# Four small transformer layers: layer 0's gate products moved beside the values' projection and behind the output product

## The diff under test

- Layer 0's gate g1 is computed behind the values' projection (bank 6), copied out by ScalarE (`gate_a`), and multiplied into `w_out0` by GpSimd. The products between sums and values are gone.
- The second norm's shift and scale and the gate g2 are computed behind the attention's output product; `w_down0` is made on VectorE after the second modulation. Two of the four up biases follow the turn, and the residual's and bias's products into the down sum stand behind the up products.
- The conditions of layers 1 and 2, and c itself, are computed ahead of layer 1's turn, with 64 columns instead of 128; `w_out1` is made on VectorE.
- The first condition products take 128 columns instead of 1 and no longer wait for `ones`; the zeroing of `v_pad` and of `ones` on GpSimd waits for the first normalised x. `gate0a` moves into the load of k0, q0, v0.
- Fillers: start 9 (was 8), after layer 0's first norm's turn 2 (was 3), and others fewer as the diff shows.

```diff
--- before.py
+++ after.py
@@ -31,8 +31,8 @@
 LOADS = [
     (("shift0a", D), ("scale0a", D)),
-    (("k0", D), ("q0", D), ("v0", D)),
-    (("gate0a", D), ("gate0m", D), ("shift0m", D), ("scale0m", D)),
+    (("k0", D), ("q0", D), ("v0", D), ("gate0a", D)),
+    (("gate0m", D), ("shift0m", D), ("scale0m", D)),
     (("o0", D), ("up0", F)),
     (("down0", F),),
     (("cond1", 2 * D), ("q1", D), ("k1", D), ("v1", D), ("o1", D)),
@@ -64,11 +64,11 @@
-IDLE = {("norm", 0, "a"): 1, ("norm", 0, "m"): 0, ("norm", 1, "a"): 3, ("norm", 1, "s"): 5, ("norm", 2, "a"): 0,
-        ("norm", 2, "m"): 0, ("norm", 3, "a"): 0, ("norm", 3, "m"): 3, ("modulate", 0, "a"): 3,
-        ("modulate", 0, "m"): 1, ("modulate", 1, "s"): 2, ("modulate", 2, "a"): 2, ("modulate", 2, "m"): 1,
-        ("modulate", 3, "m"): 0, "scores": 0, "sums": 0,
-        "context": 1, "start": 8}
+IDLE = {("norm", 0, "a"): 0, ("norm", 0, "m"): 0, ("norm", 1, "a"): 0, ("norm", 1, "s"): 4, ("norm", 2, "a"): 0,
+        ("norm", 2, "m"): 0, ("norm", 3, "a"): 0, ("norm", 3, "m"): 3, ("modulate", 0, "a"): 2,
+        ("modulate", 1, "s"): 2, ("modulate", 2, "a"): 2, ("modulate", 2, "m"): 1,
+        ("modulate", 3, "m"): 0, "context": 1, "start": 9}
+WIDE = 64
 def columns(items):
...
@@ -295,20 +295,21 @@
             pool.wait_ge(half_made, 1)
             root("0a")
+            nc.gpsimd.memset(eps_col[:, :], EPS).then_inc(eps_made, 1)
+            pool.wait_ge(xhat_ready, 1)
             nc.gpsimd.memset(v_pad[:, :, :, :], 0.0).then_inc(v_zeroed, 1)
             nc.gpsimd.memset(ones[:, :], 1.0).then_inc(ones_made, 1)
-            nc.gpsimd.memset(eps_col[:, :], EPS).then_inc(eps_made, 1)
             pool.wait_ge(vec_loaded, 16)
             nc.gpsimd.tensor_tensor(bias_o1[:, :], vcol("c"), vcol("bo1"), ALU.mult).then_inc(bias_o1_ready, 1)
-            pool.wait_ge(c_wide_ready, 1)
-            wait_weights(pool, "o1")
-            nc.gpsimd.tensor_tensor(w_out1[:, :], wcol("o1"), c_wide[:, :], ALU.mult).then_inc(gated_ready, 1)
+            pool.wait_ge(gate_copied, 1)
+            wait_weights(pool, "o0")
+            nc.gpsimd.tensor_tensor(w_out0[:, :], wcol("o0"), gate_a[:, :], ALU.mult).then_inc(w_out0_ready, 1)
+            root("1a")
             pool.wait_ge(cnd_ready, 1)
             modulation("1s", 0, 1, "gs1", "bs1")
             modulation("2a", 3, 2, "g2a", "b2a")
-            root("1a")
             root("1s")
             pool.wait_ge(cnd_ready, 2)
             modulation("2m", 5, 4, "g2m", "b2m")
@@ -347,6 +348,8 @@
                 dst = v_pad[:, :, :, :].rearrange("p r i c -> p r (i c)")
                 dst = bass.AP(dst.tensor, dst.offset, [dst.ap[0], [NI * STRIP, NR], [STRIP + HD, NI], [1, HD]])
                 nc.scalar.activation(dst, bank(6).rearrange("p (r i d) -> p r i d", r=NR, i=NI), ACT.Copy).then_inc(v_ready, 1)
+                if a == 0:
+                    nc.scalar.activation(gate_a[:, :], bank(6, at=D), ACT.Copy).then_inc(gate_copied, 1)
                 if layer == 3:
                     act.wait_ge(mask_ready, 1)
                 for g in range(NR):
@@ -460,6 +463,8 @@
                     dve.wait_ge(stats_read, norm_no(which))
                     if which in ACT_ROOTS:
                         nc.vector.bn_aggr(mv[:, :], bn[:, :]).then_inc(var_ready, 1)
+                        if which == "0m":
+                            link(modulation("0m", 6, 2))
                         dve.wait_ge(std_ready, ACT_ROOTS.index(which) + 1)
                     else:
                         link(nc.vector.bn_aggr(mv[:, :], bn[:, :]))
@@ -520,46 +525,41 @@
                     dve.wait_ge(scores_done, NR * a + g + 1)
                     nc.vector.tensor_reduce(neg_max[:, g * NI:(g + 1) * NI], bank(g, BANK).rearrange("p (i k) -> p i k", i=NI),
                                             AX.X, ALU.max, negate=True).then_inc(max_ready, 1)
-                if layer == 0:
-                    gate_weights()
                 if layer == 2:
                     fold("2m", "up2")
                     fold("3a", "q3")
                 dve.wait_ge(inv_ready, a + 1)
                 dve.wait_ge(values_done, a + 1)
                 nc.vector.tensor_tensor(att[:, :], bank(1), inv_sums[:, :], ALU.mult).then_inc(att_ready, 1)
-                if layer == 0:
-                    dve.wait_ge(cond_done, 2)
-                    n = NORMS.index("0m")
-                    nc.vector.tensor_tensor(mod_b[:, n:n + 1], bank(3, 1, 0), vcol("bshift0m"), ALU.add)
-                    nc.vector.tensor_scalar(mod_a[:, n:n + 1], bank(3, 1, 1), vcol("bscale0m"), 1.0, ALU.add, ALU.add)\
-                        .then_inc(cond_read, 1)
+            def gate_bias():
+                dve.wait_ge(gate_m_done, 1)
+                nc.vector.scalar_tensor_tensor(diag_down0[:, :], ident, vcol("bdown0"), bank(5), ALU.mult, ALU.mult)
             def gate_weights():
-                dve.wait_ge(gates_done, 1)
-                wait_weights(dve, "o0")
-                nc.vector.tensor_tensor(w_out0[:, :], wcol("o0"), bank(0), ALU.mult).then_inc(gated_ready, 1)
-                nc.vector.tensor_copy(c_wide[:, :], bank(0, at=2 * D)).then_inc(c_wide_ready, 1)
-                nc.vector.scalar_tensor_tensor(diag_down0[:, :], ident, vcol("bdown0"), bank(0, at=D), ALU.mult, ALU.mult)
                 wait_weights(dve, "down0")
                 nc.vector.tensor_tensor(w_down0[:, :, :], w[:, WCOL["down0"]].rearrange("p (c d) -> p c d", c=FC),
-                                        bank(0, at=D).rearrange("p (o d) -> p o d", o=1).broadcast_to([128, FC, D]), ALU.mult)\
-                    .then_inc(gated_ready, 1)
+                                        bank(5).rearrange("p (o d) -> p o d", o=1).broadcast_to([128, FC, D]), ALU.mult)\
+                    .then_inc(w_down0_ready, 1)
+            def modulation(which, b, done):
+                dve.wait_ge(cond_done, done)
+                n = NORMS.index(which)
+                nc.vector.tensor_tensor(mod_b[:, n:n + 1], bank(b, 1, 0), vcol(f"bshift{which}"), ALU.add)
+                return nc.vector.tensor_scalar(mod_a[:, n:n + 1], bank(b, 1, D), vcol(f"bscale{which}"), 1.0, ALU.add, ALU.add)
             dve.wait_ge(x_loaded, 16)
             normalise("0a", x[:, :], x[:, :], 0)
             dve.wait_ge(vec_loaded, 16)
-            dve.wait_ge(cond_done, 1)
-            nc.vector.tensor_tensor(mod_b[:, 0:1], bank(0, 1, 0), vcol("bshift0a"), ALU.add)
-            link(nc.vector.tensor_scalar(mod_a[:, 0:1], bank(0, 1, 1), vcol("bscale0a"), 1.0, ALU.add, ALU.add))
+            link(modulation("0a", 0, 1))
             modulate("0a")
             attention(0)
             normalise_sum("out", 0, "0m")
+            gate_bias()
             modulate("0m")
-            dve.wait_ge(cond_done, 3)
-            conditions(bank(6, BANK).rearrange("p (n t) -> p n t", t=T)[:, :, 0], "bcond1", 0, 4).then_inc(cnd_ready, 1)
+            gate_weights()
             dve.wait_ge(mask_loaded, 16)
             link(nc.vector.tensor_scalar(mask_bias[:, :], mask_i[:, :], 0.0, MASKED, ALU.is_equal, ALU.mult))
@@ -568,13 +568,16 @@
             normalise_sum("down", 0, "1a")
             modulate("1a")
+            dve.wait_ge(cond_done, 4)
+            conditions(bank(6, 4 * WIDE).rearrange("p (n t) -> p n t", t=WIDE)[:, :, 0], "bcond1", 0, 4).then_inc(cnd_ready, 1)
+            wait_weights(dve, "o1")
+            nc.vector.tensor_tensor(w_out1[:, :], wcol("o1"), bank(6, at=4 * WIDE), ALU.mult).then_inc(w_out1_ready, 1)
             dve.wait_ge(lin_done, 1)
             link(nc.vector.tensor_reduce(neg_max_k[:, :], bank(0), AX.X, ALU.max, negate=True))
             nc.vector.tensor_scalar(diag_max_k[:, :], ident, neg_max_k[:, :], None, ALU.mult).then_inc(max_k_ready, 1)
             dve.wait_ge(lin_done, 2)
             link(nc.vector.tensor_reduce(neg_max_q[:, :, 0], bank(1).rearrange("p (h d) -> p h d", d=HD), AX.X, ALU.max, negate=True))
             nc.vector.tensor_copy(neg_max_wide[:, :, :], neg_max_q[:, :, :].broadcast_to([T, H, HD])).then_inc(max_q_ready, 1)
-            fold("2a", "q2")
             dve.wait_ge(lin_done, 6)
             link(nc.vector.reciprocal(k_inv[:, :], bank(0, 1)), (lin_done, 7))
             nc.vector.scalar_tensor_tensor(context[:, :], bank(6), k_inv[:, :], const_of("blocks"), ALU.mult, ALU.mult)\
@@ -584,8 +587,9 @@
             link(nc.vector.tensor_tensor(y[:, :].rearrange("p (h d) -> p h d", d=HD), bank(5).rearrange("p (h d) -> p h d", d=HD),
                                          q_inv[:, :, :].broadcast_to([T, H, HD]), ALU.mult))
             normalise("1s", y[:, :], y[:, :], 0)
-            dve.wait_ge(cond_done, 4)
-            conditions(bank(0, BANK).rearrange("p (n t) -> p n t", t=T)[:, :, 0], "bcond2m", 4, 4).then_inc(cnd_ready, 1)
+            dve.wait_ge(cond_done, 5)
+            conditions(bank(0, 4 * WIDE).rearrange("p (n t) -> p n t", t=WIDE)[:, :, 0], "bcond2m", 4, 4).then_inc(cnd_ready, 1)
```

(69 more changed lines are left out.)

## The computation

```python
def _L0_cond_ref(x, c, wq, wk, wv, wo, w1, b1, w2, b2, wc, bc):
    cond = silu(c) @ wc.T + bc
    sh1, sc1, g1, sh2, sc2, g2 = jnp.split(cond, 6, axis=-1)   # each [B, 1, D]
    h = _ln(x) * (1.0 + sc1) + sh1
    x = x + g1 * _gqa_attn(h, wq, wk, wv, wo)
    h = _ln(x) * (1.0 + sc2) + sh2
    x = x + g2 * _mlp(h, w1, b1, w2, b2)      # gelu(h @ w1.T + b1) @ w2.T + b2
    return x

def _L1_cond_ref(x, emb, gate_msa, ...):      # linear attention; emb = gate_msa = c
    xn = layer_norm(x, norm_g, norm_b)
    q, k, v = (xn @ W + b for ...)            # q = softmax over features, k = softmax over tokens
    ctx = jnp.einsum('bnhd,bnhl->bhdl', k, v)
    y = jnp.einsum('bnhd,bhdl->bnhl', q, ctx).reshape(B, T, D)
    scale, shift = jnp.split(silu(emb) @ emb_W + emb_b, 2, axis=-1)
    h = layer_norm(y, sn_g, sn_b) * (1.0 + scale) + shift
    h = silu(h) @ out_W + out_b
    return x + gate_msa * h
# layer 2: layer norms modulated by shift and scale from c, attention, gelu MLP (512)
# layer 3: RMS norms modulated from silu(c), masked attention, gated silu MLP (512)
```

## Baseline

| | us |
|---|---|
| median of 3 runs | 68.35 (68.18 to 69.36) |
| the profiled execution | 68.3 |
| its span on the slowest core (core 4) | 66.5 |
| spans of the 8 cores | 64.2 to 66.5 |
| PE busy | 60.3 (91%) |
| PEld / ACT / DVE / POOL busy | 45.6 / 31.3 / 27.3 / 9.1 |
| granted TensorE clock, all cores | 1.00 |

### Profiler output for the unedited kernel

The page is one execution under the profiler, slowest core; times in us unless marked ns, Lnnn a source line. Parts: engine busy times, 40 slices in busy tenths (PEclk is TensorE's granted clock), DMA queues, the critical chain, the costliest instruction groups (busy, mean ns, idle before and its releaser), DMA issues.

```text
span 66.5 us, 1384 instructions; the slowest of 8 cores (64.2 to 66.5 us)
## 1 busy us (share of the span) xinstructions
PE 60.3 (91%) x550; PEld 45.6 (69%) x554; DVE 27.3 (41%) x79; ACT 31.3 (47%) x74; POOL 9.1 (14%) x32
## 2 busy tenths in 40 slices
PE   5966999999999996999999899999997999998960
PEld 2306493979898946893677388899865395885940
DVE  0043459802844235564232994133024980104520
ACT  3483032662076481550392448357694258760610
POOL 3244000000204430003770000000030000020000
PEclk9999999999999999999999999999999999999999
DMA  0895699999950000000000000000000000000001
GB/s 0 99 199 155 138 204 238 303 283 321 320 209 10 0 0 0 0 10 5 0 0 0 0 0 5 10 0 0 0 0 0 0 0 10 0 0 0 0 0 39
DMA packets 2342, 4.25 MB, mean 64 GB/s; under 512 B 416, under 2 KB 1184, under 8 KB 2336
## 3 DMA queue, kind: packets, MB, share of 16 engines
q1 hardware_dynamic: 2160, 4.14, 23.6%
q10 hardware_dynamic: 144, 0.03, 0.2%
q0 software_dynamic: 32, 0.00, 0.0%
HBM read 4.10 MB, written 0.07 MB: 63 GB/s over the span
## 4 chain that ended last, share of the span: by engine, by line
PE 59%; issue 18%; DVE 8%; POOL 4%; DMA 4%; ACT 2%; POOLq 1%
PE psum L610 57%; DMA x<-tokens 4%; POOL rstd L278 3%; PE psum L628 3%; DVE hT L490 2%; DVE bn L459 1%; DVE xhat L470 1%; DVE k_round L512 1%; POOLq L89 1%; DVE mv L465 1%; DVE base L466 1%; POOL v_pad L298 1%; ACT hs L419 1%; ACT square L371 1%; DVE y L584 0%
## 5 line engine op out<-in xcount | busy, mean ns | idle before, releaser
L610 PE MATMUL psum<-const-bfloat16-1.0 128*128 128x512 bf16 x26 | 9.5, 493 | 0.8 <-PEq L951 0.8
L278 POOL TENSOR_TENSOR rstd<-base,minus_half 128x1 f32<-128x1 f32 x6 | 3.3, 556 | 34.1 <-DVE base L454 24.4
L521 DVE TENSOR_REDUCE neg_max<-psum 128x4 fp32r<-128x512 f32 x12 | 7.4, 683 | 0.4 <-PE psum L610 0.3
L610 PEld LDWEIGHTS psum<-ident_r,neg_max 128*128 128x128 f32 x48 | 5.8, 189 | 2.4 <-DVE neg_max L521 1.5
L610 PE MATMUL psum<-ident_r,neg_max 128*128 128x128 f32 x48 | 6.3, 281 | 0.0
L610 PE MATMUL psum<-hT,w 128*128 128x128 f32 x34 | 5.6, 310 | 0.6 <-DVE hT L490 0.5
L610 PEld LDWEIGHTS psum<-const-bfloat16-1.0 128*128 128x128 bf16 x30 | 3.7, 124 | 3.6 <-issue 2.9
L610 PEld LDWEIGHTS psum<-hT,w 128*128 128x128 f32 x34 | 5.0, 216 | 1.5 <-DVE hT L490 1.4
L358 ACT ACTIVATE probsT<-psum 128x512 f32<-128x512 f32 x8 | 4.1, 600 | 3.8 <-PE psum L610 3.8
L374 ACT ACTIVATE x<-psum 128x128 f32<-128x128 f32 x7 | 1.9, 275 | 7.8 <-DVE bn L459 6.7
L610 PE MATMUL psum<-vec,const 128*128 128x128 f32 x34 | 5.0, 277 | 0.0
(11 more groups left out here) (132 smaller groups left out, 103.3 us busy)
## 6 DMA issues: line engine op xcount, KB each, us to landing
w<-weights SPq DMA_DIRECT2D x3, 512.0 KB, 8.5
w<-weights SPq DMA_DIRECT2D x3, 256.0 KB, 5.0
w<-weights SPq DMA_DIRECT2D x2, 384.0 KB, 8.0
w<-weights SPq DMA_DIRECT2D x1, 320.0 KB, 3.8
w<-weights SPq DMA_DIRECT2D x1, 192.0 KB, 3.8
const<-constants SPq DMA_DIRECT2D x1, 136.0 KB, 2.6
w<-weights SPq DMA_DIRECT2D x1, 128.0 KB, 3.4
const<-constants SPq DMA_DIRECT2D x1, 68.0 KB, 3.3
```

The costliest lines, as they stand in the source:

```text
L278: nc.gpsimd.tensor_tensor(rstd[:, :], base[:, :], minus_half[:, :], ALU.pow).then_inc(rstd_ready, 1)
L521: nc.vector.tensor_reduce(neg_max[:, g * NI:(g + 1) * NI], bank(g, BANK).rearrange("p (i k) -> p i k", i=NI), AX.X, ALU.max, negate=True). ...
L610: return nc.tensor.matmul(out, lhsT, rhs, start=start, stop=stop)
```

## Forecast, written ahead of the run

TensorE was taken to bound the kernel, the chain of waits running through its matmuls for most of layer 0. 68.35 - 1.5 - 1.5 + 0.5 = 65.85, moved to 65.7 us by a possible earlier fast pace; range 64.7 to 66.8.

## On the chip

Faster: a run takes 2.8% less time than it did.

| | before | after |
|---|---|---|
| median of all four runs of each, us | 68.27 (67.92 to 69.36) | 67.0 (66.26 to 67.58) |
| ratio, 95% interval | | 0.972 (0.964 to 0.980) |
| the profiled execution | 68.3 | 66.26 |
| spans of the 8 cores | 64.2 to 66.5 | 63.8 to 64.5 |

The ratio compares, here and in the experiments, only executions within 1.5% of the fastest of the same kernel, and so leaves out 67.58 and 67.52 us of the changed kernel and keeps 66.26 and 66.47. In the two left out one or two cores had spans of 65.6 to 65.8 us, the others 63.9 to 64.5, at granted clocks of 0.997 to 1.000. So 2.8%, or 1.9 us, is what the change gives where no core lags; over all four executions the median fell from 68.27 to 67.0, 1.3 us (ratio 0.981).

What follows compares the result with a forecast made beforehand.

Steps and rivals of the forecast that it cites:

- 0.5 us given back: Down sum and layer 1's turn: residual and bias products cost 0.4 us, condition passes replacing fillers 0.1 us.
- The opening's 1.5 us: Layer 0's opening: wait dropped, less filler behind the turn; q, k, v products at 6.9 to 7.2 instead of 8.29.
- The first products: Opening's first condition products: without the wait for the tile of ones, plus one filler, start near 4.8 instead of 5.54.
- The load that grew: Opening: the first weight load, 256 instead of 192 KB, may hand back some of the gain.
- The fast pace as an extra of up to 0.9 us: Opening: if unbroken TensorE work brings the fast pace forward, up to 0.9 us more comes off.
- The attention's 1.5 us: Layer 0's attention: gate products and wait for gate weights leave the path; output starts about 15.9, 1.5 us earlier.
- The gate product beside the values' projection: Layer 0's attention: about 0.4 us, hidden behind VectorE's key masking and maxima, which set that stretch.
- The down sum's two pairs: Between up and down products: residual's and bias's products, about 0.22 us a pair, 0.4 us together given back.
- the passes ahead of layer 1's turn: Ahead of layer 1's turn: ten condition passes replace three fillers of 0.82 us, 0.1 us worse.
- The rival: Down product to layer 1's context: slow pace adds 3 to 4 us, about 70.0; slower by over 2% given 0.02.

## Looking back

### Why the prediction was right in direction and range, and wrong in its steps

Forecast: 68.35 to 65.7 us (64.7 to 66.8), from 1.5 us in the opening, 1.5 us in the attention, 0.5 us given back, and a little for an earlier fast pace. Measured: ratio 0.972, that is 1.9 us off 68.27, about 66.4, for the executions in which every core starts well; the median of all four, 67.0, is just outside the range. That a core may miss the fast pace in some executions was no part of the forecast.

The main cause of the 1.9 us is the opening. With the opening's part of the change alone the kernel had a ratio of 0.979 to the kernel before, 1.4 us; with all the rest and the old opening, 0.998. In the profiled executions the new opening has TensorE at 2.4 GHz by layer 0's q, k, v products on all eight cores; before, five of the eight were still at 1.2 GHz there (the slow pace, at which like passes take up to twice as long), with their scores at 9.1 to 10.0 us where the other three had them at 7.4 to 7.9, and the slowest core is the time. The moves behind the opening are worth 0.5 us from the q, k, v products on, once every core is fast; as whole executions, 66.26 and 66.47 us against 66.62 and 66.65 with the new opening alone, they show 0.3.

The new opening makes late cores (span over 65.25 us) rare, but does not end them. Over every execution of the changed kernel and every one in the experiments:

| kernel | late cores | executions with a late core |
|---|---|---|
| before | 121 of 232 | 29 of 29 |
| changed | 3 of 32 | 2 of 4 |
| before, with the new opening alone | 2 of 32 | 2 of 4 |
| changed, with the old opening | 42 of 80 | 10 of 10 |
| changed, eight opening fillers instead of nine | 9 of 32 | 4 of 4 |
| changed, first two products one column wide | 25 of 48 | 6 of 6 |
| before, nine opening fillers instead of eight | 30 of 80 | 10 of 10 |
| before, first two products 128 columns wide | 9 of 32 | 3 of 4 |

In every traced execution with late cores, those had the slow pace in the opening, at its start or after a fall. The late cores of the changed kernel and of the new opening alone fell in executions without a trace; that they are of the same kind is likely, not shown.

- **The opening's 1.5 us.** Right for the slowest span, for partly other reasons. The scores start at 9.99 us on the slowest core before and at 8.70 on the slowest after, 1.3 us. Their q, k, v products start at 7.16, within the forecast of 6.9 to 7.2. The first products did not start at 4.8, though: the dropped wait bared another, for their weights, which landed at 5.12 on that core; they started at 5.26 instead of 5.54. The load that grew, from 192 to 256 KB, is the second one, for the q, k, v products, and not, as the prediction had it, the first; in the profiled execution the q, k, v products waited last for it on two cores, neither the slowest.
- **The fast pace as an extra of up to 0.9 us.** The mechanism was named but mis-weighted: it is what the opening is about. The prediction read one core, the slowest, and took its slow pace to be the kernel's. The other cores' rows in the same trace show three that had the fast pace by about 5 us and spans of 64.2 to 64.5 us, against 65.6 to 66.5. The wait for `ones` and the filler, which the prediction named, are not enough for it. The changed kernel with its first two products one column wide again kept the slow pace or fell back to it on four of eight cores (ratio 0.990), and with eight fillers it stayed slow on one (0.990). Nine fillers in the kernel before, alone, left the time as it was (0.999), and so, nearly, did 128-column products alone (median 68.12 against 68.34 us), with five of eight cores slow. The width has a part in it that the counts above show; for the ninth filler they only suggest one, and neither is enough without the other parts of the opening.
- **The attention's 1.5 us, from the gate products taken out between the sums and the values.** The size was right: sums to values went from 2.42 to 1.06 us and values to output product from 1.80 to 1.63, together 1.53.
- **The gate product beside the values' projection hides behind VectorE's masking of the keys.** Wrong. Core 1 after:

```profile
7.33 0.69 DVE L517 TENSOR_TENSOR k_round<-psum,const 128x512 fp32r<-128x512 f32 x1 [0.58 <-PE psum L614]
...
7.58 0.39 PE L614 MATMUL psum<-w,hT 128*128 128x128 f32 x2
...
7.80 0.39 PE L614 MATMUL psum<-w,sil 128*128 128x128 f32 x2
...
8.02 0.39 PE L614 MATMUL psum<-const,vec 128*128 128x128 f32 x2
...
8.34 0.51 PE L614 MATMUL psum<-k_round,q_round 32*128 32x512 f32 x4
```

  The masked keys were ready at 8.02; the scores started at 8.34, behind the gate's four passes. At equal pace, q, k, v products to scores grew from 1.27 to 1.54 us: 0.27 us exposed, and more at the slow pace (2.2 to 2.6 us in the kernel with the old opening and the moved gates).
- **0.5 us given back, by the passes moved ahead of the down products and of layer 1's turn.** Too small: 0.81. The down sum's two pairs cost 0.45 as forecast (0.4), the passes ahead of layer 1's turn 0.22 rather than 0.1, the second turn to the up products 0.05 (0.05 came back behind layer 1's turn), and layer 1 to layer 2's turn 0.14, which the prediction had not priced. It sits in GpSimd's work on layer 2's and 3's conditions, which ends in the root for layer 2's norm. Core 0 before and core 1 after:

```profile
28.96 0.16 DVE L503 TENSOR_TENSOR cnd<-psum,vec 128x4 f32<-128x4 f32 x1
...
29.22 0.27 POOL L291 TENSOR_SCALAR mod_a<-cnd,vec 128x1 f32<-128x1 f32 x1 [0.55 <-DVE cnd L503]
...
31.55 0.57 POOL L278 TENSOR_TENSOR rstd<-base,minus_half 128x1 f32<-128x1 f32 x1
```

```profile
28.91 0.41 DVE L503 TENSOR_SCALAR w_mod<-w,mod_a 128x384 f32<-128x384 f32 x1
...
29.09 0.35 POOL L291 TENSOR_SCALAR mod_a<-cnd,vec 128x1 f32<-128x1 f32 x1 [0.56 <-DVE cnd L508]
...
31.51 0.57 POOL L278 TENSOR_TENSOR rstd<-base,minus_half 128x1 f32<-128x1 f32 x1
```

  From the start of that work to the root it is 2.33 us before and 2.42 after, 0.09 of the 0.14; the weights folded on VectorE now run beside its first operation, which takes 0.35 us instead of 0.27. That the two hinder each other was not tested by itself.
- **The sum at equal pace.** Step by step from the q, k, v products on, the changed kernel against the one with the new opening alone: +0.27 - 0.01 - 1.40 - 0.17 - 0.01 + 0.05 + 0.45 + 0.22 - 0.05 + 0.14 = -0.51 us to layer 2's turn. The prediction had 1.5 - 0.5 = 1.0 us there. The exposed gate product and the larger give-back make the difference.
- **The rival** (fillers gone, TensorE back at the slow pace from the down product on, about 70.0 us) did not happen: in the changed kernel's trace like steps there take as long as before, and the granted clock reads 1.00.

Left open: how often the new opening leaves a late core, beyond 5 of 64 in eight executions; how much of the gain the ninth filler has; and the parts of the dropped wait, of the zeroing put behind the first normalised x, and of the fewer fillers around the first turn, none of which was tried by itself.

### What to carry to other kernels

When a program runs on eight cores and is as slow as the slowest, look at the same stretch on every core before pricing anything: two heaps of spans with identical steps behind the opening mean that something starts late on some of them. Count the late cores over every execution as well: with eight cores, even 30 of 80 late leaves the time unchanged, and 3 of 32 still costs most of the gain in half of the executions. Keep TensorE on wide matmuls from its first instruction until real work begins, and make tiny products wide where that costs little. An instruction put into TensorE's queue "beside" other work hides only if the next one was waiting for something later than its end; subtract the two times before calling it free.

### What the runs showed of the hardware

- The granted clock reads 1.00 over the first microseconds even where the passes run at half speed: three fillers took 1.49 us at a reading of 1.00 on core 4 before, and 0.81 on core 0. After a fall it does show: 0.50 from 7 to 9 us on a core of the kernel with narrow first products. Early on, read the pace from the durations of like instructions.
- Passes of one column are hardly shorter than passes of 128: four took 1.01 us at the slow pace and 0.58 to 0.61 at the fast one, four of 128 columns 1.19 and 0.68. Widening the two first products cost 0.1 to 0.2 us; with the rest of the new opening in place it took the late cores from 25 of 48 to 3 of 32.
- VectorE's first xhat (the normalised x) took 0.70 us while GpSimd zeroed a tile, and 0.35 us once the zeroing waited. Core 4 before, core 2 after:

```profile
4.83 0.51 POOL L298 MEMSET v_pad<- 128x512 f32 x1
4.91 0.70 DVE L470 TENSOR_SCALAR xhat<-x,mv,rstd 128x128 f32<-128x128 f32 x1 [0.75 <-POOL rstd L278]
```

```profile
5.18 0.35 DVE L475 TENSOR_SCALAR xhat<-x,mv,rstd 128x128 f32<-128x128 f32 x1 [0.75 <-POOL rstd L278]
...
5.58 0.53 POOL L300 MEMSET v_pad<- 128x512 f32 x1 [0.40 <-DVE xhat L475]
```

  The memset ends at 5.34, and 0.27 us later xhat is done. The Trainium skill, "SBUF — State Buffer", section "Who interferes with whom", says that VectorE in some modes and GpSimd take turns at one pair of ports, held for a whole instruction; the two durations agree with that.
